# Inverse norms by a power on GpSimd, packed first transfers, a count per minimum and a folded offset, in a two-block attention kernel

**Profile.** How to read it: one execution, slowest core, us unless ns; L and a number is a source line. 1 busy time by engine, 2 the same in 40 slices (tenths; PEclk the granted TensorE clock), 3 DMA queues, 4 the chain that set the end, 5 groups by cost and what they waited for, 6 DMA issues and landing times.

```text
span 167.2 us, 3866 instructions; the slowest of 8 cores (166.5 to 167.2 us)
## 1 busy us (share of the span) xinstructions
PE 154.1 (92%) x1287; PEld 105.8 (63%) x1287; DVE 126.6 (76%) x469; ACT 122.7 (73%) x401; POOL 75.3 (45%) x94
## 2 busy tenths in 40 slices
PE   7999999999999999998889999997996898999993
PEld 5975456556865457876546866765852487768671
DVE  0268898798878996886987599967599969866263
ACT  3458999999998864895367998167997477864950
POOL 0003477754784888152327424555416784630000
PEclk9999999999999999999999999999999999999999
DMA  5999920000000002000001100001000020000001
GB/s 107 225 331 326 312 105 0 4 0 0 6 0 0 2 4 65 0 4 0 2 0 41 25 0 0 4 2 43 20 6 0 0 67 0 0 4 0 0 0 63
DMA packets 3250, 7.39 MB, mean 44 GB/s; under 512 B 544, under 2 KB 1696, under 8 KB 3104
## 3 DMA queue, kind: packets, MB, share of 16 engines
q1 hardware_dynamic: 2800, 6.63, 13.3%
q10 hardware_dynamic: 432, 0.53, 1.4%
HBM read 5.84 MB, written 0.26 MB: 37 GB/s over the span
## 4 chain that ended last, share of the span: by engine, by line
PE 72%; DVE 16%; ACT 6%; issue 3%; POOL 1%; DVEq 0%; ACTq 0%
PE ps_t L463 11%; PE ps_d L605 8%; PE ps_d L588 8%; PE ps_v L483 7%; DVE rots L1005 6%; PE ps_s L447 5%; PE ps_d L650 5%; PE ps_v L408 5%; PE ps_s L431 4%; PE ps_v L503 3%; PE ps_d L567 3%; DVE prob_local L885 3%; PE ps_d L522 2%; PE ps_d L633 2%; ACT squares L770 2%
## 5 line engine op out<-in xcount | busy, mean ns | idle before, releaser
L369 POOL TENSOR_TENSOR prob_causal<-prob_causal,inv_causal 128x256 f32<-128x256 f32 (+1 forms) x32 | 25.7, 826 | 25.8 <-DVE inv_causal L912 25.7
L683 ACT ACTIVATE prob_causal<-prob_causal,nmx_causal 128x128 f32<-128x128 f32 x64 | 28.3, 446 | 1.2 <-DVE nmx_causal L870 1.1
L905 DVE COPY probT<-ps_t 128x384 f32<-128x384 f32 (+1 forms) x40 | 24.3, 608 | 6.0 <-PE ps_t L463 5.5
L375 POOL TENSOR_TENSOR prob_local<-prob_local,inv_local 128x512 f32<-128x512 f32 x16 | 16.6, 1039 | 25.3 <-DVE inv_local L916 25.2
L605 PE MATMUL ps_d<-w_qkv,hs 128*128 128x512 f32 x48 | 24.8, 611 | 2.3 <-DVE rots L1005 2.2
L691 ACT ACTIVATE prob_local<-prob_local,nmx_local 128x128 f32<-128x128 f32 x64 | 24.7, 393 | 0.0
L885 DVE CUSTOM_DVE_ANT_0 prob_local<-ps_s,masks,rn 128x128 f32<-128x128 f32 x64 | 18.4, 345 | 7.7 <-PE ps_s L447 7.7
L383 POOL TENSOR_TENSOR rots<-rots 128x512 f32<-128x512 f32 x16 | 20.4, 1273 | 7.0 <-DVE rots L1005 7.0
L1005 DVE TENSOR_TENSOR rots<-ps_d,table 128x1024 f32<-128x1024 f32 x16 | 19.4, 1216 | 1.9 <-ACT squares L770 1.8
L463 PEld LDWEIGHTS ps_t<-tables,prob_causal 128*128 128x128 f32 x96 | 10.6, 140 | 11.1 <-DVE probT L905 5.6
L463 PE MATMUL ps_t<-tables,prob_causal 128*128 128x128 f32 x96 | 16.8, 284 | 0.5 <-ACT probT L702 0.4
(11 more groups left out here) (125 smaller groups left out, 323.2 us busy)
## 6 DMA issues: line engine op xcount, KB each, us to landing
w_qkv<-in_wqkv SPq DMA_DIRECT2D x1, 1536.0 KB, 13.6
vl<-vl SPq DMA_DIRECT2D x8, 128.0 KB, 2.4
w<-in_w SPq DMA_DIRECT2D x1, 768.0 KB, 15.8
w_v<-in_wv SPq DMA_DIRECT2D x1, 512.0 KB, 7.5
w_oa<-in_wo_a SPq DMA_DIRECT2D x1, 512.0 KB, 9.8
w_ol<-in_wo_l SPq DMA_DIRECT2D x1, 512.0 KB, 15.4
w<-in_w SPq DMA_DIRECT2D x1, 384.0 KB, 16.1
tables<-in_tables SPq DMA_DIRECT2D x1, 320.0 KB, 8.3
```

Source lines behind the costliest of these rows:

```text
L369: last = nc.gpsimd.tensor_tensor(p, p, inv[0][:, two, t:t + 1].broadcast_to(p.shape), ALU.mult)
L375: nc.gpsimd.tensor_tensor(p, p, inv[1][:, i % NR[1], :].rearrange("p (w b) -> p w b", b=1).broadcast_to(p.shape), ALU.mult).then_inc(norme ...
L683: A(p[:, cols], p[:, cols], ACT.Exp, scale=-1.0, bias=nmx[0][:, slot, t:t + 1], accum_out=sums[0][:, slot, t:t + 1]).then_inc(exped, 1)
L905: V_.tensor_copy(probT[m][:, i % NPT[m], :], ps_t[:, 0:n]).then_inc(kept, 1)
```

**Timings so far.**

| what | value |
| --- | --- |
| time, median of 3 runs | 168.97 us (168.82 to 169.03) |
| the profiled execution's own time | 169.07 us |
| its span, slowest core | 167.2 us (cores: 166.5 to 167.2) |
| TensorE matmul busy | 154.1 us, 92% |
| VectorE busy | 126.6 us, 76% |
| ScalarE busy | 122.7 us, 73% |
| GpSimd busy | 75.3 us, 45% |
| granted TensorE clock | 1.000 on this core, 0.997 to 1.000 on all |
| chain that ended last, by engine | PE 72%, DVE 16%, ACT 6%, issue 3%, POOL 1% |

**Computes.**

```python
mod = (_silu(c) @ wmod)                       # six vectors: sa, ca, ga, sb, cb, gb
ga, gb: sign kept, magnitude at least 0.25
h = _layernorm(x) * (1 + ca) + sa
x = x + ga * attn(h)                          # 16 heads, d_k 8, d_v 64, causal softmax, 256 x 256
h = _layernorm(x) * (1 + cb) + sb
x = x + gb * ffn(h)

def _layer(x, wqkv, qs, ksc, wo, lg, lb, w1, b1, w2, b2):     # ffn: two of these
    h = shift_token(x)
    q, k, v = jnp.split(h @ wqkv, 3, axis=-1)                 # 8 heads of 64
    q = l2norm(q) * qs                                        # t / max(norm(t), 1e-12)
    k = l2norm(k) * ksc
    q, k = rotary_xpos(q, k)
    o = local_attention(q, k, v)                              # windows of 64 keys and the 64 before
    x = x + o @ wo
    h = shift_token(x)
    h = (h - mu) / jnp.sqrt(var + 1e-05) * lg + lb
    a, g = jnp.split(h @ w1 + b1, 2, axis=-1)
    h = a * jax.nn.gelu(g, approximate=False)
    return x + h @ w2 + b2
```

**Modification.** The inverse norms are no longer made by ScalarE (two operations) and VectorE (four) but by GpSimd, in a clamp and a power with exponent -0.5, for each sequence, layer and half. Constants, the two modulation matrices that are needed first and the conditioning vector come in one transfer; the mean matrix comes in another on the second queue, and the first sequence's input in two halves. Each minimum counts on its semaphore by itself, and each exponential waits for its own minimum. In the last layer the offset of the layer norm is folded into the bias of the first MLP product (six one-column matmuls and one addition), so the norm's gain and inverse deviation go into one operation. In the last MLP the second sequence's products have five counts and places where they had three. Several runs of matmuls on ones are shorter or gone, and the four engines' orders are new. The diff, cut:

```diff
-WARM = [16, 2, 12, 3, 12, 12]
-WARM_TURNS = {36: 8, 37: 14}
-WARM_ROTARY = {(1, 1, 0): 12}
+WARM = [12, 2, 12, 3, 12, 12]
...
-        on_act = [("lnmats", lnmats[:], lnmats_in), ("wmod_first", wmod[:, 0:2 * D], wmod_in[:, 0:2 * D]),
-                  ("wmod_rest", wmod[:, 2 * D:], wmod_in[:, 2 * D:])]
-        on_sync = [("xT0", xT[:, 0, :], xT_in[:, 0, :]), ("w_qk", w_qk[:], qk_in), ("masks", masks[:], masks_in),
+        on_act = [("first", lnmats[:, 0:first], lnmats_in[:, 0:first]), ("wmod_rest", wmod[:], wmod_in)]
+        on_sync = [("xT0", xT[:, 0, 0:P], xT_in[:, 0, 0:P]), ("xT0_rest", xT[:, 0, P:], xT_in[:, 0, P:]),
+                   ("mean", mean, lnmats_in[:, first:]), ("w_qk", w_qk[:], qk_in), ("masks", masks[:], masks_in),
...
+        def folds(s, n):
+
+            return (s, n) == (0, 2)
+
+        def biases(l, k):
+
+            return b1f[:, k:k + 1] if l == DEPTH - 1 else cols[:, l, 3 + k:4 + k]
...
-                return [[(1, 0, one(D0[s])), (1, 1, two(D0[s]))], [(0, 0, one(a)), (0, 1, two(a))],
-                        [(1, 2, one(D1[s])), (0, 2, one(b))]], one(ps_t)
+                return [[(1, 0, one(D0[s])), (1, 1, two(D0[s]))], [(1, 2, one(D1[s]))], [(0, 0, one(a))], [(0, 1, one(b))],
+                        [(0, 2, one(ps_v))]], one(ps_t)
...
-                    pool.wait_ge(S["l_newton"][s], 3 * (2 * l + n // NT + 1))
+                    pool.wait_ge(S["l_rn"][s], 2 * l + n // NT + 1)
                     scaled = rot1[s][:, n, UW // 2:].rearrange("p (h d) -> p h d", d=DH)
                     nc.gpsimd.tensor_tensor(scaled, scaled, rn[s][:, n, HL // 2:].rearrange("p (h b) -> p h b", b=1).broadcast_to(
                         scaled.shape), ALU.mult).then_inc(S["l_rawk"][s], 1)
                     yield
 
-            follow("pool", l=scales(), n=norms(), a=keys(0), b=keys(1))
+            def inverse_norms(s):
+                for k in range(2 * DEPTH):
+                    l, g = k // 2, k % 2
+                    of = slice(g * NT, (g + 1) * NT)
+                    pool.wait_ge(S["l_ss"][s], l * NU + (g + 1) * NT)
+                    nc.gpsimd.tensor_scalar(ss[s][:, of, :], ss[s][:, of, :], NORM_EPS2, None, ALU.max).then_inc(S["l_max"][s], 1)
+                    pool.wait_ge(S["l_max"][s], k + 1)
+                    nc.gpsimd.tensor_tensor(rn[s][:, of, :], ss[s][:, of, :], power[:, 0:NT, :], ALU.pow).then_inc(S["l_rn"][s], 1)
+                    yield
+
+            follow("pool", i=inverse_norms(0), j=inverse_norms(1), l=scales(), n=norms(), a=keys(0), b=keys(1))
...
-                        pe.wait_ge(maxed, c * QUAD)
+                        pe.wait_ge(maxed, exps_done(c * QUAD))
...
-                    warm(WARM_TURNS.get(i, 0), ps_t[:, 0:T])
...
-                    warm(WARM_ROTARY.get((s, l, n), 0), DB[n % 2][s][:, 0:T])
...
+                if folds(s, n):
+                    pe.wait_ge(L["cols"], 16)
+                    pe.wait_ge(L["w_1"], 16)
+                    for k in range(2 * NHC):
+                        mm(D0[s][:, T + k:T + k + 1], w_1[:, DEPTH - 1, k // NHC, k % NHC * P:(k % NHC + 1) * P],
+                           last_offset, start=True, stop=True)
...
                    p, slot = prob[1][:, i % NR[1], :], i % NR[1]
-                    act.wait_ge(maxed, i + 1)
                     for b in range(NW):
                         cols = slice(b * P, (b + 1) * P)
+                        act.wait_ge(maxed, exps_done(i) + b + 1)
                         A(p[:, cols], p[:, cols], ACT.Exp, scale=-1.0, bias=nmx[1][:, slot, b:b + 1],
...
-                def norm(g):
-
-                    n = 2 * l + g
-                    of = slice(g * NT, (g + 1) * NT)
-                    need("l_max", s, n + 1)
-                    A(rn[s][:, of, :], ss[s][:, of, :], ACT.Ln, scale=LN_SCALE).then_inc(S["l_rn"][s], 1)
-                    need("l_rn", s, 2 * n + 1)
-                    A(rn[s][:, of, :], rn[s][:, of, :], ACT.Exp, scale=-0.5, bias=bias[:, 1:2]).then_inc(S["l_rn"][s], 1)
-
-                for step, n in ((qk, 0), (qk, 1), (qk, 2), (norm, 0), (v, 0), (qk, 3), (v, 1), (norm, 1)):
+                for step, n in ((qk, 0), (qk, 1), (qk, 2), (v, 0), (qk, 3), (v, 1)):
...
-                    need("l_newton", s, 3 * (2 * l + g + 1))
+                    need("l_rn", s, 2 * l + g + 1)
                     if i >= NC + NR[1]:
                         dve.wait_ge(turned, i - NR[1] + 1)
                     for t in range(NT):
                         for j in range(2):
                             b, h = 2 * t + j, 2 * p + j
-                            last = V_.tensor_tensor_reduce(
+                            V_.tensor_tensor_reduce(
                                 out=prob[1][:, slot, b * P:(b + 1) * P], in0=ps_s[:, j, p * T + t * P:p * T + (t + 1) * P],
                                 in1=mask_local[:, t * P:(t + 1) * P], scale=rn[s][:, 2 * g + t, h:h + 1], scalar=3.4e38,
-                                op0=ALU.add, op1=ALU.min, accum_out=nmx[1][:, slot, b:b + 1])
-                    last.then_inc(maxed, 1)
+                                op0=ALU.add, op1=ALU.min, accum_out=nmx[1][:, slot, b:b + 1]).then_inc(maxed, 1)
...
+                    if n == 1 + DEPTH:
+                        V_.scalar_tensor_tensor(hT[s][:, cols], xn, g, rstd[s][:, cols], ALU.mult, ALU.mult).then_inc(S["ln_h"][s], 1)
+                        continue
...
+                if folds(s, n):
+                    V_.tensor_tensor(b1f[:], D0[s][:, T:T + 2 * NHC], last_b1, ALU.add).then_inc(folded, 1)
...
-                def bound(g):
-                    of = slice(g * NT, (g + 1) * NT)
-                    need("l_ss", s, l * NU + (g + 1) * NT)
-                    V_.tensor_scalar(ss[s][:, of, :], ss[s][:, of, :], NORM_EPS2, None, ALU.max).then_inc(S["l_max"][s], 1)
-
-                def refine(g):
-
-                    n = 2 * l + g
-                    of = slice(g * NT, (g + 1) * NT)
-                    need("l_rn", s, 2 * n + 2)
-                    V_.tensor_tensor(rsq[s][:, of, :], rn[s][:, of, :], rn[s][:, of, :], ALU.mult).then_inc(S["l_newton"][s], 1)
-                    need("l_newton", s, 3 * n + 1)
-                    V_.scalar_tensor_tensor(rsq[s][:, of, :], ss[s][:, of, :], -0.5, rsq[s][:, of, :], ALU.mult, ALU.mult
-                                            ).then_inc(S["l_newton"][s], 1)
-                    need("l_newton", s, 3 * n + 2)
-                    V_.scalar_tensor_tensor(rn[s][:, of, :], rsq[s][:, of, :], 1.5, rn[s][:, of, :], ALU.add, ALU.mult
-                                            ).then_inc(S["l_newton"][s], 1)
-
-                for step, n in ((sums, 0), (sums, 1), (bound, 0), (refine, 0), (sums, 2), (sums, 3),
-                                (bound, 1), (refine, 1)):
-                    step(n)
+                for n in range(NU):
+                    sums(n)
                     yield
```

More of the change, by code:

```diff
@@ L41 @@
 NORM_EPS2 = 1e-24
-LN_SCALE = 2.0 ** 20
 QK_SCALE = 8.0
@@ L87 @@
     "pe": (
-        "aaaasaaasatatstbtbtvtbbtstbtbtvtbtstbtvtstaatvtstaaataaatsatatvtatatavtabatavtaatsbtaabtbsvbtbbbtabt"
-        "bvtbbvbaaaabbaabbbaasabbaaasatatabtvtavbbbbababaabbsbaabbbsbbatbbbbtbbtsvbbtsvataaabtatvatbbvabbabba"
-        "aabbbbbab"),
+        "aaaasaaasatatstbtbtvtbbtstbtbtvtbtstbtvtstaaataatstvtaaatsatatvtatatbavtaatabbtaabtsvtaatsvtbbbbtbtb"
+        "vtbvbaababaabaabbbaasabbaaasabtatatvtavbbbbababaabbsbaabbbsbbtabbbbbbtsbtvbtstvaatabatvatbavbbbababa"
+        "aaabbbbbbbb"),
     "act": (
-        "aaaaaaeeaeeeakeeebebkeebbbbeckebeecebkeeeceekeeeceeeekaeaaacakeaeaeaaacaakaacaaeeceebbbbbbbbaabbaabb"
-        "bbaabbeeaeaeaaabbabbaaaabbaaeebbebbbbbbbbebbeeeaeaaaabbbabbb"),
+        "aaaaaaeeaeeeakeeebebkecbbbbeekeebeeckeeebecekeeeeceekeaeaaeaackaeeacaaakaaeaaceceebbbbbbbbaabaababba"
+        "bbeeeaeaaabbabbaaabbaaeebbebbbbbbeebbeeeaaaaabbbabbb"),
     "dve": (
-        "aaammmmaramrmmmkarkmkmrmbrkmkbkmmrmbkmrkkmrmmmkrbkmkmmrmrkmkmmkmrramkmrkamkmxkraaxraxkaakaaxakmkmkrm"
-        "rmkrbkkrbkcbycbybyabbbbyabmaaamaarmmrkaxrakrxkckxacaabxaabambbbmbbmrrybbybyrbkbybkbmbmrkmckrmcrmkrak"
-        "rkckacabaabbbbabab"),
+        "aaammmamrammrmmakrkmrkmmbmkrbkkmrmmkbrmkkmrmmkmbrkmrkmmmkmkrmrmkmamrrkmkammkrxaakxxrkakxakmmrkkmrmkr"
+        "bkkrbckbycybyabbyamaaamaarmrmkrxkrxkckaacxbaxabmbbbmbbrmrybbyrymbybkkmrkrmckmrkcrmkrakckcaabaaababbb"
+        "bb"),
     "pool": (
-        "nnnnlnlnnnnnlnnlnnannaaaaaaannnnbbbbbbbbnnnnaaaaaaaannbbnbbbbbbnnnnn"),
+        "nnlnllnnnnnnlnnnnnnaiaanaaiaaannnnbjbbjbbbbbnnnnaiaaaaiaaannbjnbbbbjbbbnnnnn"),
 }
@@ L132, in host_constants @@
     head_q = (p[:, None] // DK % QG == np.arange(QG)[None, :]) * -DK ** -0.5
-    lnmats = np.concatenate([centre, mean, head_q], axis=1).astype(np.float32)
     half = np.arange(0, DH, 2, dtype=np.float32)
@@ L151, in host_constants @@
     tables = np.concatenate([np.eye(P, dtype=np.float32), tables], axis=1)
```

(64 more changed lines are left out.)

**Outcome.** Slower: a run takes 10.1% more time than it did.

The changed kernel takes 185.99 us (median of 4 runs, 185.63 to 186.41) against 168.92 us of the kernel before (median of 4 runs): 1.101 times as long (95% interval 1.099 to 1.104). It is 17.1 us slower; the forecast was 166.6 us. Beside the last two experiments three of seven runs of the kernel before took 178.8 to 189.9 us, with cores of one die or both at a lower granted clock; they are left out of the comparisons.

A forecast was written before the change was run, and what follows sets the result against it. TensorE, busy for 92% of the span, was taken to bound the kernel; savings of 1.7 + 0.45 + 0.3 = 2.45 us, cut to 2.4, gave 166.6 us, 8 times in 10 between 163.8 and 168.9.

The forecast's parts named there:

- The price of the power: GpSimd's power on 128x16, which no row prices: taken, with the clamp, as 1 to 2.5 us.
- the wait for the inverse norms: From the clamp's start to the end of the last refining step, 1.85 us before: stays about level on GpSimd.
- The strongest way to the other side: Power of some 4 us, keys and minima waiting, four exposed places losing 1.2 us each: 171.4 us; slower had chance 0.14.
- The start, counted as zero: The merged first transfer is larger than the one it replaces; its effect was counted as zero.
- The gains: Shorter filler, one layer-norm pass fewer and earlier exponentials together save 2.45 us, cut to 2.4 for collisions.
- The one term seen bare in the trace: The last layer norm loses one VectorE pass that sits bare on the closing chain: 0.45 us saved.
- filler: Dropped matmuls on ones at the start, in second-layer turns and before a rotary transpose: a third of 4.96 us, 1.7 us.
- counts per minimum: Exponentials that start after the first minimum save perhaps 0.3 us net.
- orders: Collisions in the engines' new orders: the sum of 2.45 us is cut to 2.4.

The follow-up runs named there:

- the last two experiments: The changed kernel with the start of before: with the power 182.52 us, with a product in the power's place 165.88 us.

**Why the prediction was wrong.**

The forecast was 166.6 us, 2.4 faster; the kernel takes 185.99 us, 17.1 slower than the 168.92 of before. **The main cause is the power on GpSimd.** With only the power replaced by a product of the same tile the kernel took 169.21 us, so the power costs 16.8 us; the kernel before with the clamp and the power on GpSimd, and little else changed, took 184.7 us in one run.

- **The price of the power.** No row had one. The nearest was a GpSimd product of 128x256 in 0.61 us, and the forecast took 1 to 2.5 us, as more than a product. The power took 2.93 us for 128x16, and a product of that shape 0.215 us, 13.6 times less. Even the upper end of the forecast was too low: a product's row says nothing of a power's price.

- **The step that failed most: that the wait for the inverse norms, ahead of the scaling of the keys, would stay about level.** The old path took 1.85 us from the clamp's start to the last refining step; the new one takes 3.24 us from the clamp's start to the power's end. More of it is on the critical path: the old one ran on ScalarE and VectorE, while GpSimd had time to spare (it stood idle for 2.49 us ahead of one scaling of keys). The new one holds GpSimd itself, and the additions and scalings of keys queue behind it. Each of the eight powers stands in the chain, GpSimd's share of the chain rose from 1% to 26%, and TensorE waits 12.1 us for scaled keys. The small operations that VectorE and ScalarE were spared (6.0 and 2.8 us less busy time in all, with the rest of the change) did not make up for it.

- **The clock, which the forecast left out.** Behind two waits for the keys, in which TensorE had nothing to do (0.00 us of 3.00) or almost nothing (0.70 of 3.50), the granted clock was 0.66 and 0.51 of full for some 5 and 3.5 us, in large part the level of 1.2 GHz, and eight matmuls took 2.85 us in place of 1.92. Two kernels that differ in this one operation, both with the start of before and 1265 TensorE instructions, show 157.8 us (with the power) and 152.1 us of busy TensorE: 5.7 us of the 16.8 by which their slowest cores' spans differ (180.8 and 164.0) are slower matmuls, the other 11.1 us idle time. Core by core the slower matmuls are 2.8 to 6.3 us. The Trainium skill, "TensorE: Matmul & The Clock Gate", section "HAM oscillation — how this bites in real kernels", tells of waits for transfers after which matmuls run at half clock; the traces agree, with GpSimd in place of a transfer as what is waited for.

- **The strongest way to the other side** was named in the forecast: a power of some 4 us, keys and minima behind it, at 171.4 us with four exposed places. Its mechanism came about, and the power was even cheaper than that, but the price was far off. Eight powers stand in the chain and not four, and 16.7 us over eight are 2.1 us each and not 1.2: on the slowest cores some 1.4 us of idle TensorE and 0.7 us of slower matmuls, a part that the forecast did not have.

- **The start, counted as zero, costs 3.5 us.** With the transfers and the 16 first matmuls on ones of before put back, the changed kernel took 182.52 us. The forecast looked at the size of the merged transfer, 195 KB against 131. That was not what failed: it landed in 3.4 us against 3.3. What came late were the two that were split off, the second half of the first input and the mean matrix. In the changed kernel TensorE waited 0 to 1.63 us for the one and 0 to 1.07 us for the other, depending on the core. The larger part is that on some cores the matmuls of the start stayed at about half rate for longer. On four cores of the changed kernel twelve matmuls on ones took 2.69 to 2.72 us, and the first product of queries began at 11.00 to 11.39 us; on the other four they took 1.47 us and it began at 8.21 to 8.89 us, close to the kernel before (8.09 to 8.85 us). The spans are 183.2 to 183.8 us for the first four and 179.7 to 180.8 us for the others. Of the 2.7 us between the two groups, 1.1 had passed by the product with the mean matrix and 1.65 came behind it. With the start of before the twelve took 1.47 us on all eight cores, with the power and without. The four matmuls on ones dropped at the start are not the cause: with all the dropped ones put back but the new transfers kept, three of eight cores were still slow and the kernel took 186.77 us. What decides which core stays slow is open: waits of 0.80 and 0.81 us at the same place in one execution went with a fast and a slow core.

- **The gains were there.** Without the power and with the start of before, the rest of the change took 165.88 us against 168.97 of the kernel before beside it, 3.1 us faster; the forecast had 2.45 us for it. So the three parts add up: 3.1 us gained, 16.6 lost by the power and 3.5 by the start are 17.0 us slower. That kernel has a constant for the inverse norms, so a real way to make them would take back some of the gain. The one term seen bare in the trace is right: behind the last inverse deviation VectorE takes one pass of 0.47 us where it took 0.43 and 0.54 one after the other, 0.50 us less against a forecast of 0.45. How the rest divides among filler (forecast: 1.7 us), counts per minimum and orders was not measured, so that the sum came near says nothing for its terms. Dropping the filler did no harm while the power was there: put back, the kernel took 186.77 us and not 185.99.

**What to carry to other kernels.**

Before an operation moves to an idle engine, price it there by a row of that very operation, or else forecast with a range as wide as that ignorance; then ask what queues behind it on that engine, not how idle the engine is on average (45% here). A stall that lengthens on the path of TensorE can cost more than its length, since the matmuls behind it may run at the lower clock level. A transfer split into smaller ones is judged on the worst core, by when the last piece lands and by how fast the matmuls run behind it, as the time is the slowest core's: here some cores of one execution lost 3 us and others almost nothing.

**What the hardware showed beyond what was expected.**

- GpSimd's power: 2.93 us for 128x16 and 1.67 us for 128x8, float32, within 7 ns over the eight instances of a profile, so about 0.16 us for each column and 0.4 us beside. A product of 128x16 took 0.215 us, a clamp 0.25 us.
- Time against the power's length is bent: 0.215 us gave 169.21 us, 1.87 us (half power and half product, one run) 172.81, and 2.93 us 185.99. The first 1.65 us more, eight times, cost 3.6 us; the next 1.06 us more, eight times, cost 13.2 us. At 1.87 us the granted clock was 1.000 on all cores, at 2.93 us 0.944 to 0.972.
- From 5 to 20 us the granted clock in the records of the profiled cores stood at 1.00, before and after the change, while the twelve matmuls on ones took 0.215 us each in the changed kernel and 0.11 us in the kernel before. In that stretch the duration of equal matmuls, and not the record, told the rate.
